# Score rows of the first layer's two graph attentions: transposes of a stride-zero column in place of a scaled identity and a product with ones

## What was changed

The scaled identity (`diag`, with its two semaphores) and the matrix of ones are gone. A new helper `score_rows` makes the rows by one transpose for each graph: the weights are the score column read with stride zero as 128 x 128, and the identity streams through. In `s2` the transposes are written onto the mask in the open accumulation. The calls of all engines are in a new order, and both tables are new (cut below). On GpSimd the memset of ones is gone, and the first call of `a_rstd` waits for the constants.

```diff
 BANK_JOBS = (
...
 PAGE_TILES = (
...
-        ones = sb("ones", [P, P])
...
-        names = ("a_var a_rstd axn_ready a_hi_ready m1_hi m1_ready out1_hi m2_hi m2_ready a1_dots a2_dots a1_diag a2_diag "
+        names = ("a_var a_rstd axn_ready a_hi_ready m1_hi m1_ready out1_hi m2_hi m2_ready a1_dots a2_dots "
...
+                def score_rows(u, psum, start):
+
+                    for g in range(G):
+                        last = nc.tensor.matmul(psum[:, g * N:(g + 1) * N], a_dst(u)[:, g:g + 1].to_broadcast([P, P]), ident[:, :], is_transpose=True,
+                                                start=start and g == 0, stop=g == G - 1)
+                    return last
+
                 def s1(u):
-                    pe.wait_ge(S["a1_diag"], at(u, 1, 0))
-                    psum = claim("s1", u)
-                    nc.tensor.matmul(psum[:, 0:T], ones[:, :], pt_a(u, 0), start=True, stop=True).then_inc(J["s1"].full, 1)
+                    pe.wait_ge(S["a1_dots"], at(u, G, G - 1))
+                    score_rows(u, claim("s1", u), True).then_inc(J["s1"].full, 1)
...
                 def s2(u):
-                    pe.wait_ge(S["a2_diag"], at(u, 1, 0))
+                    pe.wait_ge(S["a2_dots"], at(u, G, G - 1))
                     if u == 0:
                         pe.wait_ge(consts_ready, 2)
                     psum = claim("s2", u)
                     nc.tensor.matmul(pairs(psum[:, 0:T]), ident_bf[:, :], mask_gt[:, :].unsqueeze(1).to_broadcast([P, G, N]), start=True, stop=False)
-                    nc.tensor.matmul(psum[:, 0:T], ones[:, :], pt_a(u, 1), start=False, stop=True).then_inc(J["s2"].full, 1)
+                    score_rows(u, psum, False).then_inc(J["s2"].full, 1)
...
-                p_c(6); g_c(7); s_c(7); h_c(7); y_c(6); p_c(7); y_c(7)
+                y_c(1); v_l2(7); h_c(5); y_l2(7); s_c(6); p_c(4); y_c(2); y_c(3); y_c(4); x_c(7); h_c(6); p_c(5); g_c(7); y_c(5); s_c(7); p_c(6)
+                h_c(7); y_c(6); p_c(7); y_c(7)
...
-                def diag(u, which):
-                    dve.wait_ge(S[f"a{which + 1}_dots"], at(u, G, G - 1))
-                    for g in range(G):
-                        last = nc.vector.tensor_scalar(pt_a(u, which)[:, g * N:(g + 1) * N], ident[:, :], a_dst(u)[:, g:g + 1], None, ALU.mult)
-                    last.then_inc(S[f"a{which + 1}_diag"], 1)
-
...
-                nc.gpsimd.memset(ones[:, :], 1.0)
...
                 def a_rstd(u):
                     pool.wait_ge(S["a_var"], at(u, 1, 0))
+                    if u == 0:
+                        pool.wait_ge(ident_ready, 2)
                     rstd(mv(u), ve(u), rs(u)).then_inc(S["a_rstd"], 1)
```

More of the change, by code:

```diff
@@ L711, in _ @@
[L711 to L712 removed]
+                warm(0, 0); warm(0, 1); xt(0); m1(0, 0); m1(0, 1); xt(1); m1(1, 0); m1(1, 1); h1(0, 0); h1(0, 1); h1(1, 0); s1(0); xt(2); h1(1, 1)
+                xt(3); p(0, 0); m1(2, 0); v1(0, 0); s1(1); m1(2, 1); xt(4); v1(0, 1); m1(3, 0); p(1, 0); fold(0, 0); m1(3, 1); v1(1, 0); v1(1, 1)
@@ new lines, in _ @@
+                m2(0, 0); m2(0, 1); h1(2, 0); h2(0); h1(2, 1); s2(0); h1(3, 0); s1(2); h1(3, 1); xt(5); m2(1, 0); p(0, 1); m2(1, 1); v2(0)
+                p(2, 0); m1(4, 0); s1(3); v1(2, 0); h2(1); y0(0); m1(4, 1); p(3, 0); v1(2, 1); s2(1); v1(3, 0); m1(5, 0); m1(5, 1); bx(0, 1)
+                v1(3, 1); m2(2, 0); f_l1(0); p(1, 1); h1(4, 0); v2(1); s_l1(0, 0); s_l1(0, 1); nodes(0, 1); h1(4, 1); xt(6); m2(2, 1); m2(3, 0)
+                bp(0, 1, 0); bp(0, 1, 1); y0(1); s1(4); h2(2); m2(3, 1); v_l1(0); bx(1, 1); s2(2); h1(5, 0); h1(5, 1); f_l1(1); p(2, 1); bx(0, 2)
@@ new lines, in _ @@
+                h2(3); v2(2); qk(0, "2q"); p(4, 0); s_l1(1, 0); s_l1(1, 1); nodes(1, 1); v1(4, 0); qk(0, "2k"); s2(3); xt(7); y0(2); m1(6, 0)
+                v1(4, 1); s_l2(0); nodes(0, 2); p(3, 1); bp(1, 1, 0); m1(6, 1); s1(5); bp(1, 1, 1); m1(7, 0); v2(3); v_l1(1); fold(0, 1); bx(2, 1)
+                bp(0, 2, 0); m1(7, 1); m2(4, 0); m2(4, 1); y0(3); f_l1(2); bp(0, 2, 1); bx(1, 2); nodes(2, 1); v_l2(0); p(5, 0); qk(1, "2q")
+                bx(3, 1); s_l1(2, 0); qk(1, "2k"); s_l1(2, 1); v1(5, 0); f_l1(3); h2(4); s_l2(1); nodes(1, 2); y_l2(0); h1(6, 0); s2(4)
@@ new lines, in _ @@
+                s_l1(3, 0); s_l1(3, 1); bp(2, 1, 0); bp(2, 1, 1); v1(5, 1); bp(1, 2, 0); bp(1, 2, 1); nodes(3, 1); v_l1(2); h1(6, 1); p(4, 1)
+                bp(3, 1, 0); v_l2(1); h1(7, 0); x_c(0); bx(2, 2); bp(3, 1, 1); v2(4); y_l2(1); qk(2, "2k"); qk(2, "2q"); y0(4); m2(5, 0); v_l1(3)
+                s1(6); s_l2(2); m2(5, 1); h_c(0); bx(4, 1); h1(7, 1); f_l1(4); h2(5); bp(2, 2, 0); x_c(1); nodes(2, 2); bp(2, 2, 1); nodes(4, 1)
+                s2(5); p(6, 0); s_l1(4, 0); s_l1(4, 1); bx(3, 2); v1(6, 0); v_l2(2); g_c(0); p(5, 1); h_c(1); s1(7); v2(5); v1(6, 1); qk(3, "2k")
@@ new lines, in _ @@
+                bp(4, 1, 0); y_l2(2); bp(4, 1, 1); y0(5); qk(3, "2q"); v_l1(4); s_l2(3); p(7, 0); m2(6, 0); m2(6, 1); v1(7, 0); bx(5, 1); s_c(0)
+                v1(7, 1); h2(6); bx(4, 2); f_l1(5); nodes(3, 2); qk(4, "2q"); bp(3, 2, 0); qk(4, "2k"); s2(6); s_l1(5, 0); bp(3, 2, 1)
+                nodes(5, 1); s_l1(5, 1); v_l2(3); m2(7, 0); m2(7, 1); p(6, 1); y_l2(3); v2(6); bp(5, 1, 0); g_c(1); bp(5, 1, 1); s_l2(4); y0(6)
+                v_l1(5); h2(7); x_c(2); s_c(1); bx(6, 1); nodes(4, 2); f_l1(6); nodes(6, 1); s2(7); bp(4, 2, 0); bx(5, 2); s_l1(6, 0); h_c(2)
@@ new lines, in _ @@
+                s_l1(6, 1); bp(4, 2, 1); qk(5, "2k"); x_c(3); p(7, 1); g_c(2); v_l2(4); bp(6, 1, 0); v2(7); bp(6, 1, 1); y_l2(4); v_l1(6); y0(7)
+                g_c(3); s_c(2); qk(5, "2q"); nodes(5, 2); x_c(4); s_l2(5); bx(6, 2); g_c(4); bx(7, 1); qk(6, "2k"); qk(6, "2q"); f_l1(7)
+                bp(5, 2, 0); s_l2(6); nodes(6, 2); s_l1(7, 0); s_l1(7, 1); bp(5, 2, 1); h_c(3); v_l2(5); nodes(7, 1); s_c(3); bp(7, 1, 0)
+                bp(7, 1, 1); y_l2(5); v_l1(7); bp(6, 2, 0); h_c(4); bp(6, 2, 1); s_c(4); v_l2(6); p_c(0); p_c(1); p_c(2); x_c(5); bx(7, 2)
@@ new lines, in _ @@
+                m1(2, 0); e1(0, 0); lrelu(1, 0); m1_hi(2, 0); exp(1, 0); m1(2, 1); weight_hi(0, 10); e1(0, 1); e2(0, 0); m1_hi(2, 1); e2(0, 1)
+                pt(1, 0); out1_hi(0, 0); xt_hi(4); m1(3, 0); out1_hi(0, 1); m1(3, 1); e1(1, 0); weight_hi(0, 11); e1(1, 1); e2(1, 0); m2(0)
+                m2_hi(0); m1_hi(3, 0); m1_hi(3, 1); h1(2, 0); weight_hi(0, 12); h2(0); e2(1, 1); h1(2, 1); lrelu(0, 1); out1_hi(1, 0); exp(0, 1)
+                h1(3, 0); lrelu(2, 0); out1_hi(1, 1); exp(2, 0); h1(3, 1); weight_hi(0, 13); xt_hi(5); weight_hi(0, 14); pt(0, 1); m2(1); e1(0, 2)
@@ new lines, in _ @@
+                pt(2, 0); m2_hi(1); e2(0, 2); lrelu(3, 0); e1(2, 0); exp(3, 0); h2(1); e2(2, 0); m1(4, 0); pt(3, 0); m1_hi(4, 0); e1(2, 1)
+                lrelu(1, 1); m1(4, 1); e2(2, 1); out1_hi(2, 0); exp(1, 1); e1(3, 0); m1_hi(4, 1); bx_hi(0, 1); m1(5, 0); e2(3, 0); m1_hi(5, 0)
+                out1_hi(2, 1); f_hi(0); pt(1, 1); m1(5, 1); rows_l1(0); m1_hi(5, 1); h1(4, 0); e1(3, 1); b_lrelu(0, 0); b_lrelu(0, 1)
+                out1_hi(3, 0); b_exp(0, 1, 0); b_exp(0, 1, 1); e1(1, 2); h1(4, 1); e2(1, 2); m2(2); m2_hi(2); e2(3, 1); out1_hi(3, 1)
@@ new lines, in _ @@
+                b_pt(0, 1, 0); b_pt(0, 1, 1); h2(2); copy_nodes(0); lrelu(4, 0); b_e(0); lrelu(2, 1); m2(3); bx_hi(1, 1); m2_hi(3); exp(2, 1)
+                xt_hi(6); exp(4, 0); h1(5, 0); f_hi(1); pt(2, 1); bx_hi(0, 2); rows_l1(1); e1(2, 2); h2(3); query(0); h1(5, 1); b_lrelu(1, 0)
+                pt(4, 0); e2(2, 2); b_exp(1, 1, 0); e1(4, 0); b_lrelu(1, 1); key(0); lrelu(3, 1); xt_hi(7); copy_nodes(1); e2(4, 0); exp(3, 1)
+                b_exp(1, 1, 1); b_exp(0, 2, 0); m1(6, 0); out1_hi(4, 0); pt(3, 1); m1(6, 1); e1(4, 1); b_pt(1, 1, 0); b_pt(1, 1, 1); e2(4, 1)
@@ new lines, in _ @@
+                b_exp(0, 2, 1); e1(3, 2); b_e(1); out1_hi(4, 1); m1_hi(6, 0); bx_hi(2, 1); lrelu(5, 0); b_pt(0, 2, 0); m1_hi(6, 1); m1(7, 0)
+                e2(3, 2); exp(5, 0); m1(7, 1); m1_hi(7, 0); f_hi(2); b_pt(0, 2, 1); bx_hi(1, 2); rows_l1(2); pt(5, 0); m2(4); heads_hi(0)
+                query(1); m2_hi(4); bx_hi(3, 1); b_lrelu(2, 0); m1_hi(7, 1); key(1); b_lrelu(2, 1); b_exp(2, 1, 0); f_hi(3); h2(4); b_exp(2, 1, 1)
+                e1(5, 0); b_exp(1, 2, 0); rows_l1(3); b_exp(1, 2, 1); h1(6, 0); b_lrelu(3, 0); b_pt(2, 1, 0); copy_nodes(2); lrelu(4, 1); e1(5, 1)
@@ new lines, in _ @@
+                b_pt(2, 1, 1); b_pt(1, 2, 0); b_pt(1, 2, 1); b_lrelu(3, 1); b_exp(3, 1, 0); exp(4, 1); b_e(2); e2(5, 0); b_exp(3, 1, 1); h1(6, 1)
+                copy_nodes(3); e2(5, 1); pt(4, 1); heads_hi(1); out1_hi(5, 0); bx_hi(2, 2); out1_hi(5, 1); e1(4, 2); x_c(0); e2(4, 2)
+                b_pt(3, 1, 0); b_pt(3, 1, 1); key(2); query(2); lrelu(6, 0); b_e(3); exp(6, 0); b_exp(2, 2, 0); m2(5); m2_hi(5); bx_hi(4, 1)
+                h1(7, 0); b_exp(2, 2, 1); f_hi(4); h2(5); rows_l1(4); h1(7, 1); b_pt(2, 2, 0); b_pt(2, 2, 1); x_c(1); copy_nodes(4); lrelu(5, 1)
@@ new lines, in _ @@
```

(98 more changed lines are left out.)

111 lines of the change are left out of this document (25 added, 86 removed), and 152 rows, old and new, of tables (BANK_JOBS, PAGE_TILES).

## What the kernel has to compute

```python
h = jnp.matmul(inp, W)                       # nodes x features
f1 = jnp.matmul(h, a[:F_, 0])                # one score for each node i
f2 = jnp.matmul(h, a[F_:, 0])                # one score for each node j
e = jax.nn.leaky_relu(f1[:, :, None] + f2[:, None, :], ALPHA)
if adj_mask is not None:
    e = jnp.where(adj_mask[None, :, :] > 0, e, NEG_INF)
att = jax.nn.softmax(e, axis=2)
h_prime = jnp.einsum('bij,bjf->bif', att, h)
return jax.nn.elu(h_prime)
```

## The kernel as it stood

| | |
|---|---|
| time, median of 3 runs | 346.78 us (345.74 to 346.83) |
| profiled execution: span of the slowest core | 343.6 us (cores: 341.9 to 343.6); its own time is not given |
| TensorE products / weight loads, busy | 327.0 us (95%) / 298.5 us (87%) |
| VectorE, ScalarE, GpSimd, busy | 284.5 us (83%), 263.0 us (77%), 109.1 us (32%) |
| granted TensorE clock, mean of each core | 0.992 to 1.000 |

### Its profile

The page is one execution under the profiler, slowest core; times in us unless marked ns, Lnnn a source line. Parts: engine busy times, 40 slices in busy tenths (PEclk is TensorE's granted clock), DMA queues, the critical chain, the costliest instruction groups (busy, mean ns, idle before and its releaser), DMA issues. The chain is left out here.

```text
span 343.6 us, 7601 instructions; the slowest of 8 cores (341.9 to 343.6 us)
## 1 busy us (share of the span) xinstructions
PE 327.0 (95%) x2520; PEld 298.5 (87%) x2520; DVE 284.5 (83%) x779; ACT 263.0 (77%) x776; POOL 109.1 (32%) x147
## 2 busy tenths in 40 slices
...
DMA packets 5509, 10.51 MB, mean 31 GB/s; under 512 B 736, under 2 KB 864, under 8 KB 5472
## 3 DMA queue, kind: packets, MB, share of 16 engines
...
## 5 line engine op out<-in xcount | busy, mean ns | idle before, releaser
L418 PE MATMUL bank<-ident,page 128*128 128x128 f32 x336 | 49.3, 275 | 3.7 <-DVE page L1025 1.7
L1316 POOL TENSOR_TENSOR page<-page,stat 128x512 f32<-128x512 f32 x32 | 35.8, 1122 | 45.7 <-DVE stat L1166 29.5
L418 PEld LDWEIGHTS bank<-ident,page 128*128 128x128 f32 x336 | 38.4, 141 | 9.1 <-DVE page L1025 3.0
L407 PE MATMUL bank<-page_f32r,mlp_w_hi 128*128 128x256 f32 x128 | 38.9, 304 | 3.5 <-DVE page_f32r L1041 3.4
L1306 POOL TENSOR_TENSOR page<-page,stat 128x256 f32<-128x256 f32 x16 | 11.9, 747 | 82.2 <-DVE stat L1082 82.2
L408 PE MATMUL bank<-page_f32r,mlp_w_hi 128*128 128x256 f32 x128 | 36.7, 287 | 0.0
L409 PE MATMUL bank<-page_f32r,mlp_w_lo 128*128 128x256 f32 x128 | 36.7, 286 | 0.0
L1291 POOL TENSOR_TENSOR stat<-stat,eps_t 128x2 f32<-128x2 f32 x32 | 9.9, 308 | 79.3 <-DVE stat L1020 79.3
L1025 DVE TENSOR_SCALAR page<-x,stat 128x256 f32<-128x256 f32 x64 | 27.6, 473 | 4.8 <-POOL stat L1293 4.7
L839 ACT ACTIVATE page<-bank,stat 128x128 f32<-128x128 f32 x64 | 22.7, 382 | 8.8 <-DVE stat L1157 8.8
L407 PEld LDWEIGHTS bank<-page_f32r,mlp_w_hi 128*128 128x128 f32 x128 | 25.0, 196 | 4.8 <-DVE page_f32r L1041 3.9
...
## 6 DMA issues: line engine op xcount, KB each, us to landing
...
```

The source lines that it names most:

```text
L407: nc.tensor.matmul(psum, lhs[0], rhs[0], start=start, stop=False)
L418: last = nc.tensor.transpose(psum[:, i * P:(i + 1) * P], s, ident[:, :])
L1316: nc.gpsimd.tensor_tensor(z, z, spread(row_inv(u)[:, g * HEADS:(g + 1) * HEADS]), ALU.mult).then_inc(S[f"b{l}_norm"], 1)
```

## Timing with the edit

New time over old: 0.9652, so faster.

The changed kernel takes 334.41 us (median, 334.21 to 334.9) against 346.4 us: ratio 0.9652, 95% interval 0.9625 to 0.968. That is 12.0 us less, where 3.9 us were forecast, and outside the forecast range. Executions in which the cores of one die ran at a lower clock and took some per cent longer are left out of every ratio here.

A forecast was written before the change was run, and what follows sets the result against it. The prediction took TensorE as the limit through the middle of the kernel. Its terms, 3.4 us (score rows), 0.3 us (VectorE) and 0.2 us (order), sum to 3.9 us off 346.78 us, giving 342.9 us; range 340.0 to 346.0 us.

The forecast's parts named there:

- The cheaper score rows: TensorE's queue: 16 products with ones, 0.43 us each, become transpose pairs of 0.22 us, saving 3.4 us one for one.
- VectorE's relief: VectorE loses 32 scalings of 0.28 us, up to 7.6 us busy, mostly off the path; gain some 0.3 us.
- The shorter way to each score row: Each score row can start about 0.5 us sooner after its dots; in the first stretch perhaps some 0.3 us gained.
- The order priced at 0.2 us: New lists move work between the stages and the tail: 0 to 1 us of gain, taken as 0.2 us.
- the middle as full with TensorE's work: Between 120 and 200 us TensorE is the limit, busy 78.34 of 80 us, so queue time saved there counts one for one.
- work moved to the end: More last-layer attention products stand late, where TensorE has gaps: 0 to 1 us of gain, taken as 0.2 us.
- The end of the kernel: The ends are not bound by TensorE's work: from 310 to 344 us it is busy 27.19 of 34 us.
- Costs added as if they did not depend on each other: Whole kernel: the gains were summed as 3.4 + 0.3 + 0.2 = 3.9 us.

## Afterwards

### Why the prediction was wrong: the order was priced at next to nothing

The main cause of the 12.0 us is the new order of the calls with its tables. With the old score rows and the new order alone the kernel took 340.53 us, 5.9 us less than before; on top of the new rows the order gave 9.5 us (343.93 to 334.41 us). The new rows alone, in the old order, gave 2.5 us.

Two points help to say where: the first unit's layer-two scores, some 83 us in, and the product that ends layer two for the last unit. The stretch between them fell from 214.8 to 204.2 us on all eight cores, and with the order alone to 207.7 us.

Point by point:

- **The cheaper score rows: price right, effect a little less than one for one.** The forecast priced a pair of transposes at 0.22 us against 0.43 us for the product with ones, 3.4 us over 16 pairs, and took it off the end one for one. The trace has the pair at 0.22 us, from 246.78 to 247.00 us. Issuing the pairs twice in the new order, 3.5 us of queue time, cost 2.9 us; the new rows in the old order gave 2.5 us. The Trainium skill ("TensorE: Matmul & The Clock Gate", Part 4) gives about 275 ns for a 128x128 PE-mode transpose, measured in the context of one kernel. The trace has 272 ns for the length of one fp32 transpose, which agrees; what one costs the queue is 0.11 us.

- **VectorE's relief taken as 0.3 us: not seen in the old order, far too small in the new.** In the old order all of the new rows' gain, 2.5 us, is less than TensorE's 3.4 us. In the new order the same scalings, done as spare work that nobody waits for, cost 3.1 us by the ratios ((0.9743 - 0.9652) x 346.4), and 3.5 us where the transposes wait for them. The stretch takes 206.4 us in both cases, against 204.2 us without scalings. The shorter way to each score row, on which the forecast put its 0.3 us, is thus not what paid; VectorE's time is.

- **The order priced at 0.2 us: the step that failed.** The forecast took the middle as full with TensorE's work, gave the new order no term for shorter waits there, and put 0 to 1 us on work moved to the end. Both were too small. Counted by instructions, about 4.3 us of TensorE's work moved out of the stretch between the two points, 3.6 us of it behind the last unit's layer-two product (an estimate from the time each form holds the queue). And about 4.2 us of waits are gone in the stretch: TensorE's visible idle time fell from 3.2 to 0.8 us, and some 1.8 us had stood in its busy share. This split is worked out, not measured by a run. With the old rows the same move was made, and some 2.8 us of waits went by the order alone, while its first 85 us took 2.1 us longer than the kernel before needed to the same point. The Trainium skill ("Perfetto Trace Analysis", Identifying the Most-Contended Engine) says that the matmul busy share is not a good measure of how close one is to the roofline. The trace agrees: at 211.99 of 215.2 us busy there were still some 5 us of waits, of which 3.2 us showed.

- **The end of the kernel: mechanism right, size too small.** The forecast said that TensorE's work does not bind the end. From the last unit's layer-two output product to VectorE's last instruction 42.35 us passed before and 41.70 us after, while TensorE's busy time from that product to the end rose from 37.80 to 40.29 us on one core. With five units' last-layer products left out there, the chain took 41.5 us on the three cores that kept the full clock. The whole kernel took 334.9 us, no less than the 334.41 us with them, as the other five cores fell to a granted clock of 0.66 to 0.84 for 5 us.

- **Costs added as if they did not depend on each other.** The forecast summed the parts one by one. Rows (2.5 us) and order (5.9 us) alone make 8.4 us, both together 12.0 us. The missing 3.6 us match the 3.5 us that VectorE's scalings cost in the new order alone. In the stretch between the two points the match is as close: 2.2 us missing, and 2.2 us for the scalings. That the new order leaves TensorE fewer other waits behind which VectorE's time could hide is the likely reason, and no run shows it by itself.

What stays open: which of the hundreds of moved calls ended which wait, how much the tables did apart from the lists, and why the last store takes some 0.9 us longer on five cores of the changed kernel. Moving two units' last-layer calls back ahead of the last unit's layer-two product gave 342.55 us, but by waits of its own (6.56 us of VectorE, 2.07 us of TensorE), so it prices no single call. Shortening three units' last-layer products to 8 of 256 columns took only some 0.3 us each out of TensorE's queue, too little to price the place where they stand.
